# A decoder of twelve mixers: slot attention unrolled with banks of its own, delta attention in another order, feature maxima by banks

**Trace summary.** How to read it: one execution, slowest core, us unless ns; L and a number is a source line. 1 busy time by engine, 2 the same in 40 slices (tenths; PEclk the granted TensorE clock), 3 DMA queues, 4 the chain that set the end, 5 groups by cost and what they waited for, 6 DMA issues and landing times. The chain is left out here.

```text
span 6017.5 us, 85022 instructions
## 1 busy us (share of the span) xinstructions
PE 5110.7 (85%) x33760; PEld 3336.7 (55%) x33760; DVE 3175.7 (53%) x5487; ACT 2053.5 (34%) x2774; POOL 776.1 (13%) x1208
## 2 busy tenths in 40 slices
PE   8259995699999999987788888883899998778798
PEld 5135553366666666664556666662555554444454
DVE  7852223678888888834315565565322226554422
ACT  3211112555555555532324445441111112323211
POOL 2000000243434344320100000000000002000000
PEclk7569996899999999977589999995899998788899
DMA  2014441112121212111000000000344431000133
GB/s 59 24 53 123 126 123 35 48 45 57 45 57 45 57 45 59 43 27 36 17 9 8 8 8 16 8 8 22 95 123 125 123 115 29 30 22 19 35 121 108
DMA packets 384722, 324.42 MB, mean 54 GB/s; under 512 B 238372, under 2 KB 279594, under 8 KB 383328
## 3 DMA queue, kind: packets, MB, share of 16 engines
q1 hardware_dynamic: 384384, 319.73, 18.3%
HBM read 284.64 MB, written 30.63 MB: 52 GB/s over the span
## 5 line engine op out<-in xcount | busy, mean ns | idle before, releaser
L558 DVE TENSOR_TENSOR f_act_g<-f_act_g,f_pu 128x512 f32<-128x512 f32 x288 | 197.8, 687 | 1093.2 <-ACT f_act_g L526 1093.2
L526 ACT ACTIVATE f_act_g<-f_pg 128x512 f32<-128x512 f32 x288 | 171.8, 597 | 1368.7 <-PE f_pu L480 1368.6
L2649 DVE SCALAR_TENSOR_TENSOR g_y<-a_f,a_cw,g_y 128x504 f32<-128x504 f32 (+2 forms) x768 | 526.8, 728 | 170.5 <-ACT g_y L2534 166.6
L2759 PE MATMUL a_f<-g_xT,a_w 128*128 128x512 f32 x1024 | 496.2, 630 | 84.8 <-DVE g_y L2649 63.2
L497 PE MATMUL f_py<-f_w_out,f_hidden 128*128 128x256 f32 x2304 | 551.1, 382 | 6.8 <-DVE f_hidden L563 6.8
L480 PE MATMUL f_pg<-g_xT,f_w_in 128*128 128x512 f32 x1152 | 550.0, 600 | 0.0
L497 PEld LDWEIGHTS f_py<-f_w_out,f_hidden 128*128 128x128 f32 x2304 | 439.8, 191 | 194.8 <-issue 140.0
L480 PE MATMUL f_pu<-g_xT,f_w_in 128*128 128x512 f32 x1152 | 544.2, 595 | 0.0
L480 PEld LDWEIGHTS f_pu<-g_xT,f_w_in 128*128 128x128 f32 x1152 | 220.4, 191 | 278.9 <-issue 278.9
L2759 PEld LDWEIGHTS a_f<-g_xT,a_w 128*128 128x128 f32 x1024 | 199.5, 201 | 301.1 <-issue 250.8
L2711 DVE SCALAR_TENSOR_TENSOR g_x_tok<-a_b,a_scale,g_x_tok 128x256 f32<-128x256 f32 x512 | 224.2, 479 | 177.2 <-PE a_b L2858 171.2
(11 more groups left out here) (477 smaller groups left out, 8995.5 us busy)
## 6 DMA issues: line engine op xcount, KB each, us to landing
f_w_in<-in_f_in_w SPq DMA_DIRECT2D x288, 256.0 KB, 2.9
f_w_out<-in_f_out_w SPq DMA_DIRECT2D x288, 128.0 KB, 2.0
f_scale<-f_comb SPq DMA_DIRECT2D x280, 128.0 KB, 3.1
f_scale<-f_comb SPq DMA_DIRECT2D x76, 256.0 KB, 3.3
a_c_row<-c_rows SPq DMA_DIRECT2D x128, 128.0 KB, 3.1
a_w<-in_a_w SPq DMA_DIRECT2D x16, 512.0 KB, 4.1
n_blocks<-a_N SPq DMA_DIRECT2D x256, 32.0 KB, 1.6
a_Nd<-n_blocks SPq DMA_DIRECT2D x64, 128.0 KB, 2.3
```

The costliest lines, as they stand in the source:

```text
L558: dve.tensor_tensor(act_g[u][:, :], act_g[u][:, :], pu[u][:, :], ALU.mult).then_inc(gated, 1)
L2649: last = dve.scalar_tensor_tensor(out, v3(f[j % 2][:, :], SEQ)[:, :, 0:SEQ - back_by], cw[(n // NBLK) % 2][:, j, TAPS - 1 - back_by:TAPS - ...
L2759: last = pe.matmul(f[j % 2][:, :], w[u][:, c, j * P:(j + 1) * P], G.xT[:, c, (n % NBLK) * BLK:(n % NBLK + 1) * BLK], start=(c == 0), stop= ...
```

**Old kernel.**

| what | value |
|---|---|
| time of the runs, median (range) | 6009.46 us (6003.39 to 6015.74) |
| time of the profiled execution | 6019.31 us |
| its span, first to last instruction | 6017.5 us |
| mean granted TensorE clock in it | 0.889 |
| busy share: PE, DVE, ACT, POOL | 85%, 53%, 34%, 13% |

**Computes.**

```python
# a1, delta attention (16 key heads, 32 value heads of 128)
conv = silu(causal_conv4(x @ W_qkv));  q, k, v = split(conv);  z = x @ W_z;  b, a = split(x @ W_ba)
alpha = exp(-exp(A_log) * softplus(a + dt_bias));  beta = sigmoid(b);  q, k = l2norm(q) / sqrt(128), l2norm(k)
for t: S = S * alpha_t;  S = S + k_t (v_t - S k_t) beta_t;  o_t = S q_t
og = o * silu(z);  og = og * rsqrt(mean(og * og) + eps) * norm_weight;  y = og @ W_out

# a2, slot attention (16 heads, 64 slots, value width 128)
q, k, v, g = x @ Wq, x @ Wk, x @ Wv, x @ Wg;  s = clip(x @ Ws, -32, 32);  z = cumlogsumexp(s)
ok_t = q_t / 8 . sum_{i<=t} k_i exp(s_i - z_t);   p = softmax(ok)
o_t = p_t . sum_{i<=t} exp(s_i - z_t) v_i
y = (o * rsqrt(mean(o * o) + eps) * g_norm_weight * silu(g)) @ Wo

# x3, feature attention (8 heads; the features of a sequence attend to those of its context)
y = softmax(q_h k_h^T / sqrt(d_h)) v_h
```

**Patch.** One list and three functions change.

- `ADDS_TO_X` gains a2.
- x3: one maximum per bank, and the next first product into a bank waits for that bank's maximum alone; another order in `both`; `attend` runs two k behind; ACT copies pO and pD to SBUF, and DVE inverts in two halves and divides there, at units 4, 5 and 6 of the tile after.
- a2: the loop is written out in 33 steps; weights are held twice; POOL multiplies the norm's weight into `wo`; no x copy, no G.y; the PSUM banks are qk (2), vb (2), og (2), b2, b3; the reciprocal goes in two halves; another order on each engine.
- a1: `delta_gates` is gone; its instructions stand in `gated_delta`'s one block, between the first projections; steps 1 to 7 have an order of their own, with projections 2 and 3 in the banks b0 and b1; from step 8 on `outputs` stands behind `merge_right`, the second `project_y` one step later (`late` = k - 10), `join` ahead of `gate`; one step more.

```diff
-ADDS_TO_X = {"x3", "x1", "a0", "a3", "a1", "f0", "f2", "f3"}
+ADDS_TO_X = {"a2", "x3", "x1", "a0", "a3", "a1", "f0", "f2", "f3"}
...
@@ x3, DVE @@
-                    dve.wait_ge(z["scored"], t * UNITS + i + 1)
-                    dve.tensor_reduce(mx[:, c, 2 * pair:2 * pair + 2, 2 * half:2 * half + 2],
-                                      pX[:, :, :].rearrange("p g (j n) -> p g j n", j=2), AX.X, ALU.max).then_inc(z["maxed"], 1)
+                    for b in range(2):
+                        dve.wait_ge(z["scored"], 2 * (t * UNITS + i) + b + 1)
+                        dve.tensor_reduce(mx[:, c, 2 * pair + b, 2 * half:2 * half + 2],
+                                          pX[:, b, :].rearrange("p (j n) -> p j n", j=2), AX.X, ALU.max).then_inc(z["maxed"], 1)
...
@@ x3, ACT, behind k == 1 of the next tile @@
+                    act.copy(oE[:, :], pO[:, 0:D])
+                    act.copy(dE[:, :], pD[:, 0:D]).then_inc(z["evicted"], 1)
...
@@ x3, PE @@
                 def both(t, k, side):
...
                     if more:
+                        first(t + 1, 2 * k + side, 0)
+                    second(t, k, g[0], 0)
+                    second(t, k, g[1], 0)
+                    second(t, k, g[0], 1)
+                    if more:
+                        first(t + 1, 2 * k + side, 1)
+                    second(t, k, g[1], 1).then_inc(z["shifted"], 1)
...
                     for k in range(QUADS):
+                        due = {0: None, 1: (t - 1, 3) if t else None, 2: (t, 0), 3: (t, 1)}[k]
                         both(t, k, 0)
-                        if k:
-                            attend(t, k - 1, pO)
+                        if due:
+                            attend(*due, pO)
...
@@ a2, POOL @@
+                    pool.tensor_scalar(wo[hp % 2][:, :, :], wo[hp % 2][:, :, :], gain[:, 0:1], None, ALU.mult).then_inc(z["wo_scaled"], 1)
...
@@ a1 @@
-    STEPS = BLOCKS + BACK
-    SLOTS, STATS = 8, 16
+    STEPS = BLOCKS + BACK + 1
+    SLOTS, V_SLOTS, STATS = 8, 9, 16
...
+        front = lambda n, j: f[j % 2] if j < 2 or n >= BACK else b2[j % 2]
+        apart = lambda n: n + BACK + 1 >= BLOCKS
+        ybank = lambda n, two, t: f[t % 2] if two and apart(n) else b2[t % 2]
...
@@ a1, PE @@
+                project(0, 0); project(0, 1); gate_logits(); project(0, 2); project(0, 3)
+                for k in range(1, MERGE):
+                    project(k, 0)
+                    project(k, 1)
+                    if k == 1:
+                        running_sums()
...
+                    project(k, 2)
+                    project(k, 3)
+                    norm_sums(k - TURN)
+                    key_products(k - TURN)
+                    turn_v(k - TURN)
+                for k in range(MERGE, STEPS):
...
                         norm_sums(turn)
                         key_products(turn)
-                    if is_block(back):
-                        outputs(back)
+                    if is_block(late):
+                        project_y(late, 1)
                     if is_block(merge):
                         merge_left(merge)
                     if is_block(turn):
                         turn_v(turn)
                     if is_block(merge):
                         merge_right(merge)
+                    if is_block(back):
+                        outputs(back)
                     if is_block(new):
                         project(new, 2)
                         project(new, 3)
+                    elif is_block(merge):
+                        project_z(merge)
                     if is_block(back):
                         sum_squares(back)
                         project_y(back, 0)
-                    if is_block(merge):
+                    if is_block(new):
                         project_z(merge)
-                    if is_block(back):
-                        project_y(back, 1)
```

More of the change, by code:

```diff
@@ L2066, in _, with silu_gate @@
-                passes(act, front_only, body)
+                def silu_gate(m):
+                    act.wait_ge(z["g_made"], 2 * (m + 1))
+                    act.activation(gate[:, :, :], w8(og[:, :], 2 * DV), ACT.Silu).then_inc(z["gate_kept"], 1)
+                for k in range(PASSES + 1):
+                    new, old = k, k - 1
+                    if is_pass(new):
+                        exp_s(new)
+                        keep_qk(new)
+                        keep_es(new)
+                    if is_pass(old):
+                        keep_pz(old)
+                        square_o(old)
+                        root_o(old)
+                    if is_pass(new):
+                        keep_v(new)
+                    if is_pass(old):
+                        keep_ot(old)
+                    if is_pass(new):
+                        exp_ok(new)
+                        silu_gate(new)
@@ L2145, in _, with project @@
+                add_y(PASSES - 1)
             @block.tensor
             def _(pe):
[L2147 to L2156 removed]
+                def project(m, signal, wanted):
+                    for j, out in wanted:
+                        for c in range(KC):
+                            last = pe.matmul(out, w[(m // NBLK) % 2][:, c, j * P:(j + 1) * P],
+                                             G.xT[:, c, (m % NBLK) * BLK:(m % NBLK + 1) * BLK], start=(c == 0), stop=(c == KC - 1))
+                    last.then_inc(signal, 1)
@@ new lines, in make_B @@
+                def make_B(n):
+                    pe.wait_ge(z["pz_kept"], n + 1)
+                    if n:
+                        pe.wait_ge(z["y_added"], n)
+                    pe.wait_ge(z["v_kept"], n + 1)
+                    for t in range(TPB):
+                        c = slice(t * P, (t + 1) * P)
+                        for h in range(2):
+                            r, j = slice(h * M, (h + 1) * M), h * TPB + t
+                            last = pe.matmul(vb[:, j * P:(j + 1) * P], esT[n % 2][r, c], pzT[r, t, :], start=True, stop=True)
+                    last.then_inc(z["b_made"], 1)
@@ L2247, in body @@
                                              start=(h == 0), stop=(h == 1))
                     last.then_inc(z["y_made"], 1)
-                passes(pe, front_only, body)
+                pe.wait_ge(z["const_here"], 48)
+                for k in range(PASSES + 1):
+                    new, old = k, k - 1
+                    if is_pass(new):
+                        project_s(new)
+                        project_qk(new)
+                    if is_pass(old):
+                        turn_pz(old)
+                    if is_pass(new):
+                        turn_es(new)
+                    if is_pass(old):
+                        make_B(old)
+                    if is_pass(new):
+                        make_A(new)
+                        make_z(new)
+                    if is_pass(old):
+                        make_o(old)
+                    if is_pass(new):
+                        make_ok(new)
+                        project_v(new)
+                        project_gate(new, 0)
+                    if is_pass(old):
+                        turn_o(old)
+                    if is_pass(new):
+                        project_gate(new, 1)
+                    if is_pass(old):
+                        make_y(old)
@@ new lines, in _ @@
+                gate_logits()
+                log_decays()
+                running_sums()
+                whole_convolution(0, 1)
+                dve.wait_ge(z["const_here"], 80)
+                for k in range(1, MERGE):
+                    whole_convolution(k, 0)
+                    whole_convolution(k, 1)
+                    if k == 1:
+                        decays(0)
+                    take_norms(k - TURN)
+                    norms(k - TURN)
+                    scaled_decays(k - TURN)
+                    attention(k - TURN)
+                    decays(k)
@@ L2719, in _ @@
+                for k in range(MERGE, STEPS):
+                    new, turn, merge, back, late = k, k - TURN, k - MERGE, k - BACK, k - BACK - 1
                     if is_block(new):
@@ L2726, in _ @@
                         convolve(new, 0, 3)
+                    if is_block(late):
+                        add_y(late, 1)
                     if is_block(turn):
                         norms(turn)
+                        scaled_decays(turn)
+                    if is_block(merge):
+                        join(merge)
                     if is_block(back):
```

679 lines of the change are left out of this document (359 added, 320 removed).

**Outcome.** Faster: a run takes 5.5% less time than it did.

| what | before | after |
|---|---|---|
| median of the runs | 6006.43 us | 5670.97 us (5669.38 to 5685.61) |
| ratio, 95% interval | | 0.9446 (0.9425 to 0.9466) |
| profiled execution, span | 6019.31, 6017.5 us | 5685.61, 5683.6 us |
| mean granted clock | 0.889 | 0.904 |

The forecast was 5702 us: a gain of 307 us, where 335 were measured. By stages (each from the first statistics of one layer norm, L186, to those of the next) the two profiled executions differ by 148.1 us in a1, 115.3 in a2 and 3.4 behind it (the layer norm's adds), and 71.5 in x3. The untouched stages differ by 4 us at most. The profiled execution of the kernel after is the longest of its four runs (5685.61 us, the other three 5669.38 to 5671.99).

What follows compares the result with a forecast made beforehand. No touched stage keeps PE at its limit throughout; PE waits for DMAs, DVE and ACT. Savings of 62 (prologue and ramp), 40, 24, 101 and 80 sum to 307; 6009.5 - 307 = 5702 us, range 5630 to 5775.

Steps and rivals of the forecast that it cites:

- The prologue: Start of a1: block 0's projections run beside the gates' chain, so block 1's convolution comes 35 us earlier, at about 1003.
- The steady steps: a1's 55 steps: the wait for `join` goes, 24.1 us a step for 24.8, 40 us in all.
- The ramp: a1's first steps: separate banks let PE run ahead, 16 us a step for 20.5, 27 us in all.
- The tail: End of a1: earlier `silu_z` and separate banks give 17.5 us a step for about 20.5, 24 us in all.
- a2: Slot attention: passes of 25.6 us for 28.42, 87 us, plus 14 at the ends and layer norm: 101.
- x3: Feature attention: maxima per bank and division off the path, a tile of 21.6 us for 27.1, 80 us in all.
- F1's place: x3: the second bank's first product, ahead of the last S and `attend` in PE's queue, costs some 0.2 us a unit.
- Clock: Rival, chance 0.13: more bank changes and short waits drop a2's clock to 0.87, 105 us lost: 5807 us.
- One queue: Rival, chance 0.18: x3 loses half its saving behind the second bank's wait, a1's 55 steps stay DVE-paced: 5782 us.
- Slower: Rival, chance 0.03: TensorE falls to half clock in a1's 55 steps, +462 us less the other 267: 6204 us.

Runs made afterwards that it cites:

- join_back: The changed kernel with `join` put back behind `attention` on DVE in a1, nothing else; 5719.6 us.
- all_three: The changed kernel with pz_early, inverse_first and, in a1's steps 1 to 7, ACT's first taps of the next block moved earlier; 5611.8 us.
- pz_early: The changed kernel with a2's `turn_pz` ahead of the projection of q and k, and ACT's copy of pz ahead of q, k and es; 5637.6 us.
- gain_on_dve: The changed kernel with a2's norm weight as a product on DVE again, no product on POOL; 5716.8 us.
- reciprocal_whole: The changed kernel with a2's reciprocal in one instruction behind the variance again; 5721.4 us.
- first_order_back: The changed kernel with x3's second first product ahead of three second products again instead of one, maxima still per bank; 5670.0 us.
- one_maximum: The changed kernel with one DVE instruction for the maxima of both banks of x3 again; 5734.4 us.
- join_back_no_inverse: The kernel join_back with POOL's elimination left out, so a1's output is not the reference's; 5668.4 us.
- inverse_first: The changed kernel with the DMAs bringing a1's first inverse put ahead of those taking away N of block 6 on SP's queue; 5673.0 us.

**Why the prediction was right.**

The measured 5671 us lies 31 us below the forecast, inside the range that it gave for itself (5630 to 5775). The places of the gain are those that were named; the sizes are off by up to 24 us a term, to both sides, and partly cancel. By its terms:

| term | forecast | measured |
|---|---|---|
| a1, prologue to block 1's convolution | 35 | 41 |
| a1, ramp, to block 8's first projection | 27 | 19 |
| a1, 55 steps | 40 | 40 (51 in steps 9 to 62, 10 lost in step 8) |
| a1, tail | 24 | 48 |
| a2 with its layer norm | 101 | 119 |
| x3 | 80 | 71 |

**The prologue** came out 6 us better: the running sums that I had at 995.5 are copied out by 989.4, and the second convolution of block 0 follows at once.

**The steady steps** are right in mechanism: `join` was the wait, and join_back shows that without its move nothing is gained. The working had errors that cancel. PE's own work is 23.7 us, not 23.2: the 0.5 of smaller waits that I took off is not there (before, all waits of PE but those for `join` come to 2.9 us in 54 steps), and the step that I read, with its 1.49, is one of 22 that wait. The chain that I charged with 0.5 ends just in time: in the step shown `gate` is done at 1764.32 and ACT's square at 1765.41, and `sum_squares` starts at 1765.56 behind projections 2 and 3, without a wait. And I left half of the clock's loss, where all of it went. Step 8 I had not costed: 10 us. Also, 55 x 0.7 is 38.5. That the 40 is met is chance.

**The ramp** failed at "14.0 and about 1.9 for ACT (`decay`, then the first tap)". ACT also does `silu_conv` (1.91), a square and two table loads (1.28 each) between `keep_v` and the first tap; 4.9 us were measured where 1.9 stood. all_three, where the wait falls to 1.93, shows that the order of ACT was the cause.

**The tail** was mis-sized at "17.5 a step, nearer to the row's clock than to full clock": behind a first one of 20.4, steps are 14.3 to 16.6 us. I took the clock as a property of the stage. It goes with the order and the banks: 0.72 before, 0.86 with shared banks, 0.93 after.

**a2**: the pass is 25.2 where 25.6 stood, with the one wait that was forecast (1.27 for 1.7), removed by pz_early. (23.7 and 1.7 make 25.4; the recorded 25.6 is 0.2 more than its terms.) `turn_o` was called the tightest; gain_on_dve and reciprocal_whole show that it had no slack. Putting back one of the two pieces costs 1.2 or 1.6 of the 3.2 us a pass; both together, and the new order and banks by themselves, were not run. Of the 119 us 31 x 3.2 make 99; I had 14 for the ends where some 19 came. In the profiles 18.5 us lie ahead of the stage's first `make_y` (69.3 us after its beginning for 87.8) and 3.4 in the layer norm, while the last pass gains nothing. Which of the moves at the start did it no run shows.

**x3**: a tile at full clock is 21.7 for 21.6; the loss against 80 is in the four tiles that still fall to a lower clock. The 0.2 a unit for F1's place is not borne out (first_order_back). The 128x512 reductions on the loop in place of a 128x1024 one are worth 66 of the 71 us, as one_maximum shows, with the clock that comes with them. The Trainium skill ("Perfetto Trace Analysis", Optimizing Scalar/DVE Operations) says that grouping operations can help where the engine is saturated, and that breaking instructions up may help where an engine that is not saturated leaves bubbles on others. With DVE busy 208 of 337 us, and PE's idle time before F that the maxima end down from 84.7 to 18.0 us on the two pages of the profile, the runs agree with its second half.

**The rivals.** Clock: a2 stayed at 0.99 and x3 rose to 0.95, so changing banks more often did not lower it. The Trainium skill ("TensorE: Matmul & The Clock Gate", A second HAM failure mode: psum-queue depth-cycling) tells of a kernel that cycles through PSUM banks, in which TensorE idles briefly between groups and its clock swings between the two levels. Here the cycling of banks by itself brought no fall. Short idle times went with one in a1 (join_back, 0.98, against 1.00 in join_back_no_inverse) and with none in a2 (gain_on_dve and reciprocal_whole, 1.00); why the two stages differ no run shows. One queue: first_order_back shows that F1's place costs nothing, and DVE with POOL keeps pace once `join` is early. Slower: a1's steps went to a clock of 1.00, the other way.

**What to carry to other kernels.**

A wait of 0.9 us on the bounding engine cost nearly twice that in a1, once as a wait and once in the clock; in a2 such waits cost no clock, so read the clock's row before counting on it. Look for the instruction that is late on another engine's in-order queue, and move it ahead of what can wait. Split an operation when it is on a loop with the bounding engine (the maxima, the reciprocal), and check what stands in front of the next product once it is split. When a stage's start is made faster, read the queues that feed its first steps, SP's too: 10 us of the ramp's gain were lost in step 8, of which SP's order explains 3.7 (34.9 to 31.2 in inverse_first).

**What the runs showed that was not expected.**

- The same 26 us of waits for `join` took 51 us: 1339.1 us for 1288.0 (join_back against join_back_no_inverse), with a mean clock of 0.98 for 1.00. In a2 such waits took only their own time.
- POOL's products beside DVE's raise N (128x512, both operands in SBUF) from 0.683 to 0.829 us in the mean, but leave the convolution's 0.738 as it is (its mean is 0.738 in both). In single steps the difference is larger (N took up to 2.4 us), and `sum_squares` waits in just the steps in which one of DVE's operations is long.
- A slower ramp did not shorten the wait for the inverse (7.30 us for 5.75): it hung on a DMA that stood behind another on SP's queue, and it was there with POOL's elimination left out too (5.84).
- An untouched stage, a3, took 186.1 to 198.8 us in these runs, a spread of about 0.2% of the whole; that scatter is in every difference of times above.
